# Rearranging the ends of the eight groups in a fused transformer kernel

**Profile.** The page is one execution under the profiler, slowest core; times in us unless marked ns, Lnnn a source line. Parts: engine busy times, 40 slices in busy tenths (PEclk is TensorE's granted clock), DMA queues, the critical chain, the costliest instruction groups (busy, mean ns, idle before and its releaser), DMA issues. The chain is left out here.

```text
span 2726.0 us, 51397 instructions
## 1 busy us (share of the span) xinstructions
PE 2436.4 (89%) x19699; PEld 2159.8 (79%) x19699; DVE 1864.0 (68%) x5237; ACT 1500.5 (55%) x4456; POOL 488.3 (18%) x345
## 2 busy tenths in 40 slices
PE   8717999999999999999999999999999924799997
PEld 5516888888888888888888888888888824799997
DVE  4556777777777767777777776777777667445453
ACT  2135675667566666756675675667566510244442
POOL 4441011001100100110010011001100020165654
PEclk9858999999999999999999999999999955799999
DMA  6822224322432432243234224322422310133331
GB/s 215 256 88 78 94 86 155 117 84 93 151 109 81 149 120 86 86 163 107 81 120 141 97 79 147 124 86 86 157 92 94 132 54 0 66 107 91 109 89 20
DMA packets 128447, 292.45 MB, mean 107 GB/s; under 512 B 14880, under 2 KB 69320, under 8 KB 128208
## 3 DMA queue, kind: packets, MB, share of 16 engines
q1 hardware_dynamic: 115072, 277.97, 30.0%
q0 software_dynamic: 7680, 10.49, 2.1%
q10 hardware_dynamic: 5456, 0.76, 0.2%
HBM read 262.95 MB, written 26.23 MB: 106 GB/s over the span
## 5 line engine op out<-in xcount | busy, mean ns | idle before, releaser
L838 ACT ACTIVATE arena<-bank,nmx 128x256 f32<-128x256 f32 x1024 | 480.2, 484 | 58.9 <-DVE nmx L1276 57.2
L1031 PE MATMUL bank<-parts 128*128 128x256 f32 x3072 | 418.3, 287 | 25.3 <-DVE parts L1271 25.3
L1031 PEld LDWEIGHTS bank<-parts 128*128 128x128 f32 x3072 | 392.6, 194 | 28.2 <-DVE parts L1271 27.1
L844 ACT ACTIVATE arena<-bank 128x512 f32<-128x512 f32 x472 | 258.5, 595 | 277.6 <-PE bank L1061 277.6
L1285 DVE TENSOR_SCALAR arena<-arena,rrec 128x256 f32<-128x256 f32 x1024 | 326.7, 361 | 18.0
L1276 DVE TENSOR_REDUCE nmx<-bank 128x2 f32<-128x512 f32 x512 | 331.5, 682 | 1.6
L716 POOL TENSOR_TENSOR rstd<-veps,minus_half 128x2 f32<-128x2 f32 (+1 forms) x56 | 42.8, 764 | 1413.2 <-DVE veps L237 1413.2
L1061 PE MATMUL bank<-ident,arena 128*128 128x128 f32 x2048 | 279.7, 280 | 11.9 <-DVE arena L1285 11.9
L1069 PE MATMUL bank<-arena 128*64 128x256 f32 x2048 | 277.5, 391 | 9.0 <-ACT arena L849 8.4
L1052 PEld LDWEIGHTS bank<-parts 64*128 64x128 f32 x3072 | 197.4, 185 | 108.1 <-issue 92.0
L1052 PE MATMUL bank<-parts 64*128 64x256 f32 x3072 | 249.8, 295 | 13.3 <-ACT arena L838 13.3
(11 more groups left out here) (269 smaller groups left out, 3759.2 us busy)
## 6 DMA issues: line engine op xcount, KB each, us to landing
parts<-cut_tiles SPq DMA_DIRECT2D x384, 512.0 KB, 3.2
cut_tiles<-parts SPq DMA_DIRECT2D x24, 512.0 KB, 4.0
ctx_nat<-in_ctx_dram SPq DMA_DIRECT2D x16, 512.0 KB, 4.5
attn<-in_L_ffn_wg_dram SPq DMA_DIRECT2D x7, 1024.0 KB, 4.8
attn<-in_L_ffn_wu_dram SPq DMA_DIRECT2D x7, 1024.0 KB, 8.3
attn<-in_L_ffn_wd_dram SPq DMA_DIRECT2D x7, 1024.0 KB, 5.8
xg<-in_x_dram SPq DMA_DIRECT2D x12, 512.0 KB, 5.4
out_dram<-z SPq DMA_DIRECT2D x8, 512.0 KB, 4.9
```

Of the source, the lines that this page charges most:

```text
L838: last = act.activation(probs[N % 2][u][:, t, :], bank[u][:, t * S:(t + 1) * S], ACT.Exp, bias=nmx[:, u, t:t + 1], accum_out=rsum[:, u, t: ...
L844: act.activation(pT[u][:, :, :], bank[2 + u][:, :].rearrange("p (k q) -> p k q", k=BT), ACT.Copy).then_inc(pT_saved, 1)
L1031: last = pe.matmul(b[:, w * S:(w + 1) * S], tile[i][:, w, k, :], src[j][:, k, cols], start=(k == 0 and n == 0), stop=(k == DK - 1 and n == 2))
```

**Old kernel.**

| what | value |
|---|---|
| time, median of 3 runs (lowest to highest) | 2728.26 us (2720.22 to 2729.29) |
| the profiled execution: time, span | 2727.75 us, 2726.0 us |
| TensorE busy | 2436.4 us, 89% of the span |
| TensorE weight loads | 2159.8 us, 79% |
| VectorE busy | 1864.0 us, 68% |
| ScalarE busy | 1500.5 us, 55% |
| GpSimd busy | 488.3 us, 18% |

**Task.**

```python
x = x + _L0_xcond_ref(cond, _layernorm(x), ctx, W, U)
# narrow layer: 256 -> 64, each of the 64 widened to 16, ReLU, summed again, 64 -> 256
s = x_n @ Win + bin_;  h = relu(s[..., None] * W1 + b1);  g = (h * W2).sum(-1) + b2
x = x + (g @ Wout + bout)                     # x_n = _layernorm(x)
# transformer block on _layernorm(x): 16 heads of 64 channels
h1 = adaln(x); x = mha(h1, h1) + x
h2 = adaln(x); x = mha(h2, context) + x
h3 = adaln(x); x = a * gelu(gate) @ w2 + x    # a, gate = split(h3 @ w1 + b1)
# eight experts, top 2, with a capacity
x = x + _L1_ffn_ref(_layernorm(x), router_w, wg, wu, wd)
```

**Patch.** The narrow layer's ReLUs and sums begin at slots 25 and 26 instead of 28 and 29, with one accumulator instead of two. The first normalisation, transpose and modulation of the next group's lane 0 are put into the feed-forward units, as is lane 1's normalisation in part; the down product trails the up product by three units instead of two. In `begin` the scores of slot 0 stand ahead of the query/key products of slots 1 and 2, and a value product moves there from slot 0. One up product moves from slot 31 to slot 30. Mean and variance come from VectorE's aggregate instruction, the second normalisation of the block's input moves to GpSimd, and the third one, of the finished group, is spread over slots 1 to 5.

```diff
...
 lowT = arena[:, 512:768]
-mlpT = lowT
-acc = [hat[:, t, :] for t in two]
+mlpT = arena[:, 768:1024]
 relus = [ctx_nat[:, j, :] for j in range(4)]
...
 def turns_busy(s):
-    return s <= 5 or 8 <= s <= 12 or s >= 15 and s != SL - 2
+    return s <= 5 or 8 <= s <= 12 or 15 <= s < SL - 2
...
 def up_bank(u):
-    return (u - 1) % 4 if u else 4
+    return (4, 6)[u] if u < 2 else (u - 2) % 4
...
             pool.wait_ge(varB_ready, var.next())
+            pool.tensor_scalar(veps[:, r], aggr[:, r, 1], EPS, None, ALU.add).then_inc(veps_ready, 1)
+            pool.wait_ge(veps_ready, ve.next())
             pool.tensor_tensor(rstd[:, r], veps[:, r], minus_half[:, r], ALU.pow).then_inc(rstdB_ready, 1)
...
             for l in two:
-                part = slice(2 * BT * l, 2 * BT * (l + 1))
+                r, n = lane_slice(l), slice(GT + BT * l, GT + BT * (l + 1))
                 pool.wait_ge(varB_ready, var.next())
-                pool.tensor_tensor(x2_rstd[:, part], x2_var[:, part], minus_half[:, :], ALU.pow).then_inc(x2_scaled, 1)
+                pool.tensor_scalar(x2_var[:, n], x2_aggr[:, r, 1], 1.0 + EPS, EPS * EPS, ALU.mult,
+                                   ALU.add).then_inc(x2_veps_ready, 1)
+                pool.wait_ge(x2_veps_ready, xe.next())
+                pool.tensor_tensor(x2_rstd[:, n], x2_var[:, n], minus_half[:, 0:BT], ALU.pow).then_inc(x2_scaled, 1)
+        def x2_apply(g):
+            pool.tensor_scalar(x2_var[:, 0:GT], x2_aggr[:, :, 1], EPS, None, ALU.add).then_inc(x2_veps_ready, 1)
+            pool.wait_ge(x2_veps_ready, xe.next())
+            pool.tensor_tensor(x2_rstd[:, 0:GT], x2_var[:, 0:GT], minus_half[:, :], ALU.pow).then_inc(x2_veps_ready, 1)
+            pool.wait_ge(x2_veps_ready, xe.next())
+            for t in range(GT):
+                last = pool.tensor_scalar(hat[:, t, :], xgs[g % 2][:, t, :], x2_aggr[:, t, 0:1], x2_rstd[:, t:t + 1],
+                                          ALU.subtract, ALU.mult)
+            last.then_inc(hat_started, 1)
         def slots(g):
+            x2_apply(g)
             if g:
...
                 pool.wait_ge(x3_stored, 16 * g)
-            pool.wait_ge(x2_normed, g + 1)
+                pool.wait_ge(x3_normed, g)
+            pool.wait_ge(hat_started, g + 1)
...
             if s == SL - 1:
-                unit(g, 1)
-                unit(g, 2)
+                gated_hi_of(g, 0)
+                gated_hi_of(g, 1)
+                if g < G - 1:
+                    relus_of(g + 1, range(6, 8))
+                gelu_of(g, 2)
...
                 act.activation(warm[:, 2 * g:2 * g + 1], ones[:, 0:1], ACT.Gelu)
-                unit(g, 0)
+                gelu_of(g, 0)
+                gelu_of(g, 1)
+            if s == SL - 1:
+                gated_hi_of(g, 2)
             if g < G - 1:
-                if s == 28:
-                    relus_of(g + 1, range(0, 4))
-                if s == 30:
-                    relus_of(g + 1, range(4, 6))
-                if s == 31:
-                    relus_of(g + 1, range(6, 8))
+                if s in (25, 26):
+                    relus_of(g + 1, range(2 * s - 50, 2 * s - 48))
+                if s in (28, 29):
+                    relus_of(g + 1, range(s - 24, s - 23))
...
         def begin(g):
-            lane_hi(6 * g + 1, 0, 4)
             save_qk(g, 0)
...
                            ACT.Copy).then_inc(v_ready, 1)
+            exps(g, 0, 0)
             save_qk(g, 1)
-            exps(g, 0, 0)
             exps(g, 0, 1)
...
             for u in range(3, UNITS):
-                unit(g, u)
-                if u == 4 and more:
-                    hi_ctx(g + 1)
+                gelu_of(g, u)
+                if u == UNITS - 1 and more:
+                    act.activation(warm[:, 2 * g + 1:2 * g + 2], ones[:, 0:1], ACT.Exp)
+                gated_hi_of(g, u)
...
                     if u == 3:
-                        relus_of(g + 1, range(8, 11))
-                    if u == 6:
-                        relus_of(g + 1, range(11, 12))
-                    if u == 7:
-                        relus_of(g + 1, range(12, 14))
-                    if u == 8:
-                        relus_of(g + 1, range(14, 16))
+                        relus_of(g + 1, range(8, 10))
+                    if u == 4:
+                        relus_of(g + 1, range(10, 12))
+                    if 5 <= u < 9:
+                        relus_of(g + 1, range(u + 7, u + 8))
+                    if u == 10:
+                        hi_ctx(g + 1)
+                    if u == 13:
+                        lane_hi(6 * g + 7, 0, 4)
...
             if g < G - 1:
-                act.activation(warm[:, 2 * g + 1:2 * g + 2], ones[:, 0:1], ACT.Exp)
                 begin(g + 1)
...
-            pe.wait_ge(mlp_ready, g + 1)
+            pe.wait_ge(relu_used, INNER * (g + 1))
...
                 turn_first(g, 1, 7)
-            if g and s == 5:
+            if g and s == 6:
                 pe.wait_ge(x3_normed, g)
                 turn_tiles(ctx_nat, 0, 7).then_inc(x3_turned, 1)
-            if g and s == 6:
+            if g and s == 7:
                 pe.wait_ge(x3T_saved, DK * (g - 1) + 1)
                 turn_tiles(ctx_nat, 1, 7).then_inc(x3_turned, 1)
-            if g and s == 7:
-                pe.wait_ge(x3T_saved, DK * g)
-                route(7)
-            if s + 2 < SL:
-                if s:
-                    pe.wait_ge(o_ready, N)
-                else:
-                    pe.wait_ge(x2_scaled, 2 * g + 2)
+            if 0 < s < SL - 2:
+                pe.wait_ge(o_ready, N)
                 m = s // 2 + 1
...
                 pe.wait_ge(exp_ready, 2 * SL * (g + 1))
-                up(g, 1)
                 up(g, 2)
...
                 attend_out(g, s - 1)
-            if s == SL - 1:
...
             weigh(s)
+            if s == SL - 2:
+                up(g, 1)
+            if g and s == 7:
+                pe.wait_ge(x3T_saved, DK * g)
+                route(7)
...
             last.then_inc(v_done, 1)
-            proj_qk(g, 1)
             pe.wait_ge(qk_ready, SL * g + 1)
             scores(g, 0)
+            proj_qk(g, 1)
             proj_qk(g, 2)
+            pe.wait_ge(x2_scaled, 2 * g + 2)
+            proj_v(1, 0, 5, 0).then_inc(v_done, 1)
...
-            pe.wait_ge(gated_ready, UNITS * g + u + 1)
+            pe.wait_ge(gated_ready, UNITS * g + max(u, 1) + 1)
...
                 up(g, u)
-                down(g, u - 2)
                 if u == 3:
                     attend_out(g, SL - 1)
+                if more and u == 10:
+                    narrow_out(g + 1)
+                if more and u == 13:
+                    turn_first(g + 1, 0, 4)
+                down(g, u - 3)
                 if u == 5:
                     turn_normed(g, 3)
-                if more and u == 11:
-                    narrow_out(g + 1)
-                if more and u == 14:
-                    turn_first(g + 1, 0, 4)
+            down(g, UNITS - 3)
             down(g, UNITS - 2)
...
         def stats_of(tiles, src):
-            layer_norm_stats(dve, tiles, src, own, ln_own, varB_ready)
+            for t in tiles:
+                dve.bn_stats(stats[:, t, :], src(t)).then_inc(ln_own, 1)
+            dve.wait_ge(ln_own, own.next(len(tiles)))
+            for t in tiles:
+                last = dve.bn_aggr(aggr[:, t, :], stats[:, t, :])
+            last.then_inc(varB_ready, 1)
...
+            if g and s == 8:
+                save_logits(g - 1, 7)
             if s == SL - 1:
-                more = g < G - 1
                 gated(g, 1)
+                gated_lo(g, 0)
+                gated_lo(g, 1)
                 if more:
-                    narrow(g + 1, range(4, 5))
-                gated_lo(g, 1)
+                    narrow(g + 1, range(6, 7))
                 gated(g, 2)
-                if more:
-                    narrow(g + 1, range(5, 6))
-                gated_lo(g, 2)
...
             else:
-                if j == 0:
-                    first_norm(g, 1)
-                elif j == 1:
+                if j == 1:
                     modulate(6 * g + 2, 0, 7, GB * g + 1)
+                    if g:
+                        x3_stat(0)
                 elif j == 2:
                     lane_lo(6 * g + 2, 1, 7)
+                    if g:
+                        x3_stat(1)
                 elif j == 3 and g:
-                    stats_of(range(GT), of(z))
+                    x3_stat(2)
+                    x3_stat(3)
+                    x3_aggr()
                 elif j == 4 and g:
-                    apply_to(range(GT), of(z), of(ctx_nat), x3_normed)
-                elif j == 5:
-                    x2_apply(g)
-                elif j == 7 and g:
-                    save_logits(g - 1, 7)
+                    dve.wait_ge(rstdB_ready, rs.next())
+                    x3_apply(0)
+                    x3_apply(1)
+                elif j == 5 and g:
+                    x3_apply(2)
```

(146 more changed lines are left out.)

**After the run.** Run time went down by 2.8%.

The changed kernel takes 2649.93 us (median of four runs, 2648.34 to 2653.5), where the kernel before took 2726.73 us beside it (four runs). The ratio is 0.9723, 95% interval 0.971 to 0.9737: 76.8 us or 2.8% faster, where 52 us had been forecast (2728.26 to 2676), and under the low end of the range.

What follows compares the result with a forecast made beforehand. TensorE was taken as the bound; about 58 us from waits at group ends, `begin`, the last slot and the third normalisation, less two charges of 3 us, gave 2676 us, 8 times in 10 between 2660 and 2702.

Steps and rivals of the forecast that it cites:

- Time can only come from a few waits, and nearly all of them stand at group ends: TensorE, busy 44.49 of 45 us between group ends, can gain only from its few waits, nearly all at group ends.
- the sum: Forecast gains of 31, 9, 11 and 6.6 us, about 58 us together, against two charges of 3 us each.
- The first operand's wait and the slow matmuls behind it: At seven group ends, a 3.26 us wait and 1.23 us of slow start before the first query/key product vanish: 31 us.
- Slot 0's scores and the last slot's transposes: In `begin`, waits for exponentials go, less 0.5 us new wait each: 9 us; last slot's waits for normalised probabilities: 11 us.
- The third normalisation: Its wait of 6.6 us in all should go when it is spread.
- The two charges against it: Some 3 us for a longer chain before group 0, and 3 us for the earlier narrow layer.
- the strongest counter-case: In slots 25 to 31, ReLUs and sums push ScalarE and VectorE past TensorE: 71 us lost, 2745 us; slower 0.04.

**Why the prediction was right in direction and too small.**

The main cause of the 76.8 us: TensorE, which bounds the eight groups, lost its waits, in two kinds; over seven groups its idle time fell from 62.3 to 7.4 us, and its busy time, in part by the clock, by 19.3. About half is the order of work at group ends: with three orders put back (the first operand of a group made late, slot 0's scores behind a later product, one up product a slot later) the changed kernel took 2689.45 us instead of 2649.93. The rest is VectorE's norm work: with the aggregate instruction and the second normalisation on GpSimd undone alone it took 2668.26 us, and with these, the third normalisation's spread and the three orders undone together 2724.68 us, 35 more than with the orders alone, which is the time of the kernel before (ratio 0.9998, 0.9988 to 1.0008). Some 13 of these 35 us show only where the parts are undone together, so they belong to the norm work no more than to the orders.

- **"Time can only come from a few waits, and nearly all of them stand at group ends": this step failed.** Measured between the starts of score products, the seven group ends (from slot 28 of one group to slot 1 of the next) became 50 us shorter, 523.9 to 473.7, and slots 1 to 28 of the eight groups 26 us, 1359.8 to 1334.0. For the slots the sum had only the third normalisation's 6.6 us; the shorter statistics had no term in it, and no reason was given for that. The argument made later, that VectorE at about 78% busy has room for them, fell too: undoing them and the move to GpSimd cost 18 us, most of the 25 us between forecast gain and result. VectorE has room on average, but its order is fixed: in that run six short operations of 0.15 to 0.17 us, in three steps that wait for one another, pushed the next slot's row maxima back by 0.5 us, and TensorE waited 0.40 us at the end of that slot's chain. Of the 1.77 us that slots 1 to 28 of one group lost so, the list of waits shows some 0.9; where the rest goes is open. The sign was on the list of the kernel before, which the sum passed over, 21 waits of TensorE for ScalarE's copies of value products (columns: total us, times, longest):

```profile
PE bank L1069 <- ACT arena L849: 8.4, 21, 0.5
```

- **The first operand's wait and the slow matmuls behind it: right.** Forecast were 31 us for both. The wait of 3.26 us is gone at all seven ends. Made late again in the changed kernel, where it waits only 2.10 us, the operand cost 23 us. The slow matmuls are the clock: behind the wait the granted clock stood at 0.79 over 8 us, which is a time at the lower of its two levels, 1.2 GHz, amid 2.4. With the wait of the kernel before filled by 22 unused matmuls at each end, every window of 4 us over the seven groups was granted 1.00, and the kernel took 2715.96 us instead of 2724.38, ratio 0.9969: 8.4 us by the medians and 11.2 in the trace, where the sum had 7 x 1.23 = 8.6. The Trainium skill, "TensorE: Matmul & The Clock Gate", Part 1, says that the throttled state is the default and that activity releases it. The filled wait agrees with that, for nothing but activity was added.
- **Slot 0's scores and the last slot's transposes: right, a little smaller.** Both waits went, and the 0.5 us of new wait that had been allowed for in slot 0 came, as 0.59 us, eight times. Putting these two orders back besides the late operand cost 16 us (2673.18 to 2689.45), against 20 in the sum.
- **The third normalisation: right, a little smaller.** In one piece again it cost 4 us by the medians, which is not clear of noise, and 5.6 in the trace, where its wait of 0.9 us came back seven times; the sum had 6.6.
- **The two charges against it: one came, one does not show.** The longer chain before group 0 was to cost 3 us. The first query/key product starts at 224.71 us after the change and at 223.01 before, but at 223.04 and 221.38 in two runs that keep the changed order there, so a charge of that size does not stand out of the scatter. The narrow layer's earlier start was to cost 3 us, and it costs about that, though in one place only: in slot 30 VectorE's copy stands behind two of its sums, and TensorE waits 0.49 us there, seven times. Slots 22 to 29, which hold the first of the ReLUs, keep TensorE busy for 45 of 45 us, and in slots 30 and 31 that wait is the only one. So the strongest counter-case, ScalarE and VectorE pushed past TensorE in slots 25 to 31, did not happen.
- **The group ends came out near their sum partly by luck.** Forecast for them were 31 + 9 + 11 us less 3 for the narrow layer, 48, and they gave 50. But with the three orders put back the ends grew by 42 us only (473.7 to 515.3); the other 8.6 us up to the kernel before come from the other parts of the change.
- The range was too narrow at its fast end: it allowed for less gain by new waits, and for no gain in the slots beyond the third normalisation.

**What to carry to other kernels.**

Where one engine bounds and the others feed it in a fixed order, a busy share of 75 to 80% of a feeder does not mean room: look where its extra work falls in the slot's chain, and compare the starts of a recurring instruction slot by slot, which shows losses that the list of waits leaves out. Look for chains of tiny operations ahead of the instruction that the next stage needs, and for a fused instruction in their place, even if they are a few per cent of the engine's time: here such chains and one scaling, 40 of VectorE's 1289 us over seven groups, cost 18 us, though which of the two did was not run. Count a wait of TensorE with the slow matmuls behind it, and undo the parts of a change both singly and together: here the single costs made 62 us and the joint one 75.

**What the hardware showed that was not expected.**

The clock can fall without any idle time that the profile shows. In slot 7 of the changed kernel's fourth group, 16 routing matmuls of eight columns each keep TensorE busy by the profile, which models the ends of matmuls, and what follows is slow; timeline and window of that place:

```profile
984.68 1.95 PE L1039 MATMUL bank<-routerT,arena 128*128 128x8 f32 x16
986.56 1.55 PE L1076 MATMUL bank<-parts 64*128 64x256 f32 x12
```
```profile
984.00:992.00 8.00, 8.00 (x62) 7.30 (x59) 2.86 (x8) 3.12 (x10) 0.00 (x0) 0.79 0.25 79
```

Twelve score matmuls took 1.55 us there instead of 0.98, at a granted clock of 0.79 over 8 us in which TensorE was busy for all 8. It came at this place once in seven groups, and twice in each of two other runs (first operand made late; statistics undone), so the same instructions can pass without it. Behind waits of 2.10 us, with the first operand made late, the clock fell at five of seven ends.

The second normalisation's scaling went to GpSimd without a wait for it, although it is slow there. Rows of the costliest groups after, the second normalisation's scaling on GpSimd and the like on VectorE (columns: count, busy us, mean ns, idle us before):

```profile
L758 POOL TENSOR_SCALAR hat<-xg,x_aggr,x_rstd 128x256 f32<-128x256 f32 x32 | 38.9, 1227 | 0.9
```
```profile
L1276 DVE TENSOR_SCALAR hat<-z,aggr,rstd 128x256 f32<-128x256 f32 x64 | 23.3, 406 | 0.1
```

One takes 1227 ns on GpSimd and 406 on VectorE, but over the seven groups no wait of another engine ends on GpSimd. What the move alone is worth was not run.
